# Value rounds, score dealing, block change and adjacency turning rearranged in a four-layer graph kernel

## What was changed

In wide steps the five value rounds of a step stand at units 3, 5, 7, 9 and 10, one each, where two stood at unit 10; in narrow steps rounds go in pairs, at units 5 and 9 and the last pair at unit 1 of the next step. The 24 scores of a wide step are dealt 2, 2, 1, 3, 1, 3, 1, 3, 1, 4, 3 over the units instead of 3, 2, 2, 2, 2, 3, 2, 2, 2, 2, 2. At a change of block, rows and tables are loaded in parts, each as soon as the old one has been read for the last time, and each part has a semaphore of its own. Layer 0 reads the adjacency once: each natural tile is summed by DVE and turned by PE, ACT copies it out, whole turned blocks are stored, and a product like that of layer 3 then runs over the turned blocks, two of them still resident and four loaded again, with the norm taken group by group. The core of the diff:

```diff
-        turned_block = [late[:, 0:TURNED_W].rearrange("p (c n) -> p c n", c=T),
-                        bigf[:, 0:TURNED_W].rearrange("p (c n) -> p c n", c=T)]
+        turned_block = [bigf[:, 0:TURNED_W].rearrange("p (c n) -> p c n", c=T),
+                        late[:, 0:TURNED_W].rearrange("p (c n) -> p c n", c=T)]
+        NAT = 4
+        natural = [*(bigf[:, TURNED_W + i * N:TURNED_W + (i + 1) * N] for i in range(NAT - 1)),
+                   late[:, TURNED_W:TURNED_W + N]]
...
-        TABLES = 17
+        TABLES = (48, 48, 48, 48, 48, 32)
 
         def block_number(kind, b):
 
             return b if kind is MAIN else MAIN.blocks + b
+
+        def first_of_block(s):
+
+            return isinstance(s.k, int) and s.k == 0 and s.j == 0
+
+        def rows_leave(s):
+
+            return isinstance(s.k, int) and s.k == LAST - 1 and s.j == 1 and next_block(s.kind, s.b)
+
+        def rows_left_until(kind, b):
+
+            return (MAIN.nt - 1) * b if kind is MAIN else (MAIN.nt - 1) * MAIN.blocks + (REST.nt - 1) * b
+
+        def wait_tables(eng, s, u):
+            e = u // 2
+            eng.wait_ge(tables_in[e], TABLES[e] * (block_number(s.kind, s.b) + 1))
+            settle(eng)
...
-                with eng.Fori(1, LAST) as k:
+                with eng.Fori(1, LAST - 1) as k:
                     body(Step(kind, b, k - 1, 1), heads_of(kind, b, k), heads_of(kind, b, k + 1), None)
+                body(Step(kind, b, LAST - 2, 1), heads_of(kind, b, LAST - 1), heads_of(kind, b, LAST), None)
...
         def old_rounds(before, u):
 
-            return (ROUNDS - 1,) if u == 0 else ()
+            if before.kind is MAIN:
+                return (ROUNDS - 1,) if u == 0 else ()
+            return (ROUNDS - 2, ROUNDS - 1) if u == 1 else ()
 
         def rounds_at(s, u):
 
-            return {3: (0,), 5: (1,), 7: (2,), 10: (3, 4)}.get(u, ())
-
-        def spread(n, u):
-
+            if s.kind is MAIN:
+                return {3: (0,), 5: (1,), 7: (2,), 9: (3,), 10: (4,)}.get(u, ())
+            return {5: (0, 1), 9: (2, 3)}.get(u, ())
+
+        def spread(s, n, u):
+
+            if s.kind is MAIN and n == MAIN.chunks:
+                return (0, 2, 4, 5, 8, 9, 12, 13, 16, 17, 21, 24)[u]
             return min(n, -(-u * n // UNITS))
...
+        ORDER = {0: (4, 5, 0, 1, 2, 3), 3: (0, 1, 2, 3, 4, 5)}
...
+            def load_natural(n):
+                r = rows_of(n)
+                sp.dma_start(natural[n % NAT][0:r, :], adj[n * P:n * P + r, :]).then_inc(natural_in[n % NAT], 16)
+
+            def pieces(b):
+                for c0, c1 in ((0, 6), (6, 12), (12, 18), (18, T - 1)):
+                    yield (adj_t[c0 * P:c1 * P, b * BW:b * BW + cols_of(b)].rearrange("(c p) n -> p c n", p=P), P, c0, c1)
+                yield adj_t[(T - 1) * P:N, b * BW:b * BW + cols_of(b)].unsqueeze(1), TAIL, T - 1, T
+
+            def store_turned(b):
+                for rows, r, c0, c1 in pieces(b):
+                    sp.dma_start(rows, turned_block[b % 2][0:r, c0:c1, 0:cols_of(b)]).then_inc(turned_out[b % 2], 16)
+
+            def load_turned(L, i, part):
+                b = ORDER[L][i]
+                for rows, r, c0, c1 in list(pieces(b))[part:part + 1 if part < 3 else None]:
+                    sp.dma_start(turned_block[i % 2][0:r, c0:c1, 0:cols_of(b)], rows).then_inc(turned_in[L][i % 2], 16)
...
-            for b in range(2, NB):
-                sp.wait_ge(rs_done, BT * (b - 1))
-                load_adj(b, rs_in)
-
-
-            for b in range(2):
-                sp.wait_ge(rs_done, T if b == 1 else BT * (NB - 1))
-                load_adj(b, gp[0]["adj"])
-            for b in range(NB):
-                cols = min(BW, N - b * BW)
-                for c in range(T):
-                    gc, r = b * T + c, rows_of(c)
-                    if kept_turned(c):
-                        sp.wait_ge(gp[0]["act"] if gc % 2 == 0 else gp[0]["dve"], gc // 2 + 1)
-                        sp.dma_start(adj_t[c * P:c * P + r, b * BW:b * BW + cols], aT[0:r, gc % 4, 0:cols])\
-                            .then_inc(turned_out[gc % 4], 16)
-                if b + 2 < NB:
-                    sp.wait_ge(gp[0]["tr"], T * (b + 1))
-                    load_adj(b + 2, gp[0]["adj"])
+            for n in range(T):
+                if n + NAT < T:
+                    sp.wait_ge(tile_turned, GROUPS * (n + 1))
+                    sp.wait_ge(rs_done, n + 1)
+                    load_natural(n + NAT)
+                if n % BT == BT - 1 or n == T - 1:
+                    sp.wait_ge(tile_kept, GROUPS * (n + 1))
+                    store_turned(n // BT)
+
+
+            for j in range(2):
+                sp.wait_ge(turned_out[j], 80 * (NB // 2))
+            for i in range(2, NB):
+                sp.wait_ge(sums_made[0], i - 1)
+                for part in range(4):
+                    load_turned(0, i, part)
...
             def step(before, s, n1, n3, fresh, more_values, rows_of_next=None):
-                if rows_of_next:
-                    sp.wait_ge(part_done, s.number + 2)
-                    settle(sp)
-                    load_rows(rows_of_next, [0])
                 if n1:
                     maxima_out(n1)
-                if rows_of_next:
-                    load_rows(rows_of_next, [1])
                 if n3:
                     load_max(n3)
+                if rows_of_next:
+                    early = s.kind.nt - 1
+                    if rows_of_next.kind.nt > early:
+                        sp.wait_ge(part_done, s.number + 2)
+                        settle(sp)
+                        load_rows(rows_of_next, [early])
                 if n1:
                     sp.wait_ge(kq_free, s.number + 1)
                     settle(sp)
                     load_exp(n1)
                     maxima_in(n1)
-                if rows_of_next:
-                    load_rows(rows_of_next, range(2, rows_of_next.kind.nt))
...
+                if after:
+                    for t in range(min(kind.nt - 1, ahead[0].kind.nt)):
+                        sp.wait_ge(rows_left, rows_left_until(kind, b) + t + 1)
+                        settle(sp)
+                        load_rows(ahead[0], [t])
                 s0, s1 = heads_of(kind, b, LAST)
                 step(Step(kind, b, LAST - 1, 1), s0, s1, ahead[1], fresh, False, ahead[0])
                 step(s0, s1, ahead[0], ahead[2], False, False)
                 if after:
+                    for e in range(5):
+                        sp.wait_ge(tables_left, 5 * block_number(kind, b) + e + 1)
+                        settle(sp)
+                        load_tables(ahead[0], e)
                     sp.wait_ge(tables_free, block_number(kind, b) + 1)
                     settle(sp)
-                    load_tables(ahead[0])
+                    load_tables(ahead[0], 5)
 
             s0, s1, s2 = Step(MAIN, 0, 0, 0), Step(MAIN, 0, 0, 1), Step(MAIN, 0, 1, 0)
...
+            pe.wait_ge(w_kept, len(w_jobs()))
+            pe.wait_ge(cleared, 3)
+            for n in range(T):
+                r = rows_of(n)
+                pe.wait_ge(natural_in[n % NAT], 16 * (n // NAT + 1))
+                for g in range(GROUPS):
+                    count = GROUPS * n + g
+                    if count >= 4:
+                        pe.wait_ge(tile_kept, count - 3)
+                    for c in range(4 * g, min(4 * g + 4, T)):
+                        mm = pe.transpose(psS[0:rows_of(c), count % 4, c % 4 * P:c % 4 * P + r],
+                                          natural[n % NAT][0:r, c * P:c * P + rows_of(c)], ident[0:r, 0:r])
+                    mm.then_inc(tile_turned, 1)
+
...
                 r = s.kind.rt
+                if first_of_block(s):
+                    wait_tables(pe, s, u)
...
                     for u in range(UNITS):
                         unit(s, u, turn)
-                        here = jobs[spread(len(jobs), u):spread(len(jobs), u + 1)]
-                        early = 2 if u == 0 else 1
+                        here = jobs[spread(s, len(jobs), u):spread(s, len(jobs), u + 1)]
+                        early = 2 if u == 0 and s.kind is MAIN else 1
                         for n, c in here[0:early]:
                             score(n, c, freed)
                         if before:
                             for rnd in old_rounds(before, u):
                                 if u == 0:
                                     pe.wait_ge(exp_done[before.j], UNITS)
-                                values(before, rnd)
+                                values(before, rnd, first_of_block(s) and rnd < ROUNDS - 1)
                         if rounds_at(s, u) and 0 in rounds_at(s, u):
                             pe.wait_ge(v_padded, turn + 1)
                         for rnd in rounds_at(s, u):
-                            if rnd == ROUNDS - 2:
+                            if u == UNITS - 1:
                                 pe.wait_ge(exp_done[s.j], UNITS - 1)
```

(161 more changed lines are left out.)

273 lines of the change are left out of this document (65 added, 208 removed).

## The program it belongs to

```python
def adj_product0(x, adj, W, b):
    a_hat = adj + eye(N)
    d = rsqrt(sum(a_hat, axis=-1))
    return relu(((a_hat * d[:, None] * d[None, :]) @ x) @ W + b)
...
def _L2_gnn_ref(x, spatial_encoding, edge_encoding, Wq, Wk, Wv, Wo):
    n, d = x.shape                      # 2708, 128
    h = Wq.shape[0] // d                # 8
    q = (x @ Wq.T).reshape(d, n, h)     # 128 heads
    k = (x @ Wk.T).reshape(d, n, h)
    v = (x @ Wv.T).reshape(d, n, h)
    a = jnp.einsum('dnh,dmh->dnm', q, k) * d ** (-0.5)
    a = a + spatial_encoding + edge_encoding      # both are adj
    a = jax.nn.softmax(a, axis=2)
    out = jnp.einsum('dnm,dmh->dnh', a, v)
    return out.reshape(n, h * d) @ Wo.T
...
x = _layernorm(x + layer0(x)); x = _layernorm(x + layer1(x))
x = _layernorm(x + layer2(x)); return _layernorm(x + layer3(x))
```

## The kernel as it stood

| What | us |
|---|---|
| Time, median of 3 runs | 14487.93 (14487.86 to 14506.92) |
| Profiled execution's own time | 14484.62 |
| Its span | 14482.8 |
| PE busy | 13404.9 (93%) |
| DVE busy | 12402.5 (86%) |
| ACT busy | 12329.7 (85%) |
| POOL busy | 4835.2 (33%) |
| Idle of ACT before the exponentials (L1119), most ended by PE's logits (L815) | 1211.2 |
| Idle of DVE before the maxima (L1423), most ended by PE's scores (L810) | 1522.7 |

### Its profile

How to read it: one execution, slowest core, us unless ns; L and a number is a source line. 1 busy time by engine, 2 the same in 40 slices (tenths; PEclk the granted TensorE clock), 3 DMA queues, 4 the chain that set the end, 5 groups by cost and what they waited for, 6 DMA issues and landing times. The chain is left out here.

```text
span 14482.8 us, 289919 instructions
## 1 busy us (share of the span) xinstructions
PE 13404.9 (93%) x87490; PEld 5763.1 (40%) x87490; DVE 12402.5 (86%) x39688; ACT 12329.7 (85%) x14237; POOL 4835.2 (33%) x9237
## 2 busy tenths in 40 slices
PE   5889999999999998999999899999989999899998
PEld 3333333333333333333333333333334444444445
DVE  3778888888888887888888788888879999799995
ACT  1679999988999998999999899999989999799994
POOL 0023333333333333333333333333333333333331
PEclk8889999999999999999999999999999999999999
DMA  6442222232222222222222222222223233323334
GB/s 270 162 113 60 60 60 60 59 72 68 55 54 55 54 55 80 55 55 55 55 55 55 80 55 55 55 55 54 54 73 74 74 74 74 83 74 74 74 74 142
DMA packets 1185411, 1071.50 MB, mean 74 GB/s; under 512 B 723066, under 2 KB 1019018, under 8 KB 1175786
## 3 DMA queue, kind: packets, MB, share of 16 engines
q1 hardware_dynamic: 1185318, 1070.34, 28.7%
HBM read 974.25 MB, written 107.16 MB: 75 GB/s over the span
## 5 line engine op out<-in xcount | busy, mean ns | idle before, releaser
L1423 DVE CUSTOM_DVE_ANT_0 arena<-psP,arena 128x452 f32<-128x452 f32 (+3 forms) x16896 | 9861.3, 621 | 1522.7 <-PE psP L810 1373.8
L1119 ACT ACTIVATE arena<-psS 128x1024 f32<-128x1024 f32 (+1 forms) x8448 | 7650.7, 916 | 1211.2 <-PE psS L815 1037.8
L815 PE MATMUL psS<-arena 75*128 75x512 bf16 (+1 forms) x16896 | 5289.3, 357 | 490.8 <-ACT psS L1097 464.7
L810 PE MATMUL psP<-arena 72*128 72x452 bf16 (+1 forms) x16893 | 5397.1, 361 | 297.3 <-DVE part_max L1423 284.7
L1097 ACT ACTIVATE psS<-arena 128x1024 f32<-128x1024 f32 (+1 forms) x4608 | 4271.9, 927 | 291.8 <-DMA arena<-adj_t 145.7
L847 PE MATMUL psO<-arena 128*32 128x512 f32 (+4 forms) x36864 | 4018.4, 523 | 0.0
L810 PEld LDWEIGHTS psP<-arena 72*128 72x128 bf16 (+1 forms) x16893 | 1748.5, 106 | 4019.8 <-DVE part_max L1423 2404.1
L1242 POOL TENSOR_TENSOR arena<-arena 9x512 f32<-9x512 f32 (+1 forms) x2304 | 2626.5, 1140 | 184.1
L1440 DVE TENSOR_TENSOR psS<-psS,arena 128x512 f32<-128x512 f32 (+1 forms) x3840 | 2425.8, 632 | 89.2 <-PE psS L815 89.0
L815 PEld LDWEIGHTS psS<-arena 75*128 75x128 bf16 x16896 | 1566.8, 99 | 1824.4 <-ACT psS L1097 1162.1
L837 PE MATMUL psS<-ident,arena 128*128 128x128 f32 (+1 forms) x14080 | 2122.6, 269 | 0.0
(11 more groups left out here) (131 smaller groups left out, 2589.5 us busy)
## 6 DMA issues: line engine op xcount, KB each, us to landing
arena<-k_parts SPq DMA_DIRECT2D x1536, 380.8 KB
arena<-q_parts SPq DMA_DIRECT2D x3072, 24.0 KB
arena<-v_tiles SPq DMA_DIRECT2D x768, 88.0 KB, 3.0
arena<-in_adj SPq DMA_DIRECT2D x20, 2708.0 KB, 12.8
arena<-in_adj SPq DMA_DIRECT2D x38, 1354.0 KB, 8.6
adj_t<-arena SPq DMA_DIRECT2D x105, 256.0 KB, 2.0
arena<-q_parts SPq DMA_DIRECT2D x1536, 15.5 KB
arena<-adj_t SPq DMA_DIRECT2D x15, 1536.0 KB
```

The source lines that it names most:

```text
L810: pe.matmul(psP[0:r, c % 3, 0:w], q_max[s.j][0:KQ, t * P:t * P + r], k_max[s.j][0:KQ, cc * CW:cc * CW + w], start=True, stop=True).then_in ...
L815: return pe.matmul(psS[:, pair(s.j, u) + x, 0:kind.w].rearrange("p (t n) -> p t n", t=kind.nt), k_exp[s.j][0:KQ + 3, c * P:(c + 1) * P], q ...
L1119: act.activation(probs[:, u, :, 0:w], psS[:, slot:slot + 2, 0:w], ACT.Exp, scale=2.0)\
L1423: dve.tensor_tensor_reduce(junk[0:r, c % 3, 0:w], psP[0:r, c % 3, 0:w], adj_rows[0:r, t, cc * CW:cc * CW + w], 1.0, LOWEST, ALU.add, ALU.m ...
```

## On the chip

Run time went down by 1.4%.

The kernel takes 14284.92 us (median, 14282.09 to 14290.08) against 14487.9 us, a ratio of 0.9858 with a 95% interval from 0.9841 to 0.9875: 203 us faster, within the forecast range and a little over half of the forecast gain. At 1.4% the gain is clear of the noise, but under the 2% that is called faster on this record; by that mark the outcome is "the same", to which the forecast gave a chance of 0.04.

What follows compares the result with a forecast made beforehand. PE was taken to bound the wide steps, only just. Gains of 155 us (wide), 90 (narrow), 85 (changes of block) and 35 (layer 0) sum to 365 us, giving about 14,120 us, between 13,920 and 14,350 us.

Steps and rivals of the forecast that it cites:

- Wide steps: 512 wide steps: moving one value round from unit 10 to unit 9 leaves 0.3 us gain per step, about 155 us.
- The first half of the argument: Wide steps: the moved round fills PE's 0.53 us gap before unit 10's logits; two single rounds cost 0.22 us more.
- The step that failed: Wide steps: three or four scores behind a round taken as even, since DVE has three buffers; could give back part.
- the way to lose that the forecast named: Wide steps: uneven dealing starves DVE, PE waits for score buffers; 0.6 us more per step, 307 us, about 14,585 us; thought unlikely.
- Narrow steps: 256 narrow steps: two more pairs of rounds, less some DVE waiting, leave about 0.35 us per step, 90 us.
- the 0.2 us per join: Narrow steps: a pair of rounds costs 1.32 us and a single one 0.76 us, so pairing saves 0.2 us per pair.
- Change of block: Five changes of block: PE works 2.07 of 20 us, 18 us lost; loading parts early saves about 85 us.
- Start: Layer 0: stream of transfers hardly shorter despite one adjacency reading saved; the norm now overlaps the product; 35 us.

## Looking back

### Why the prediction was right in direction and size range, and wrong in two of four terms

The main cause of the gain is the change of block: five times per run every engine had stood nearly still while tables of adjacency for the next block were loaded (PE was busy for 2.07 of 20 us), and DVE had waited for its rows before that. Loading each part as soon as its old content had been read for the last time, and waiting for each part by itself, took 169 of the 203 us. With the loads issued late again, 107 us of the gain were lost. Two other parts of the change worked against it: the uneven dealing of scores in the wide steps and the placing of the value rounds in the narrow steps. With even dealing the kernel took 14099.02 us, a ratio of 0.9721 to the kernel before instead of 0.9858.

- **Wide steps, forecast 155 us, measured 49 us.** The first half of the argument held and was too small. It said that moving one of the two value rounds from unit 10 to unit 9 fills PE's wait of 0.53 us for ACT's seed and costs 0.22 us, so 0.3 us remain. With the move and even dealing the step took 18.68 us instead of 19.13, so the move was worth 0.45 us. The wait went as forecast. What was mis-sized is the cost: PE's busy time per step rose by 0.08 us (18.14 to 18.22), not by the 0.22 us read from the rows of single rounds.
- The step that failed is the one that took the new dealing of scores as even, "since DVE has three buffers". It costs 0.36 us per step behind single rounds and 0.26 us with the pair put back, which leaves 0.09 us of the 0.45. PE is busy for the same 18.2 us per step with either dealing; what differs is how long it waits. Busy time (first number after 500.00, the window's line) and all waits of PE (us in total, times, longest) in 500 us, some 26 steps, of a wide block: in the kernel before, in the change with even dealing, and in the change:

```profile
5000.00:5500.00 500.00, 473.90 (x2982) 187.68 (x2983) 444.16 (x1439) 454.38 (x471) 177.90 (x312) 1.00 0.22 54
...
PE psS L815 <- ACT psS L1097: 14.3, 27, 0.5
...
PE psP L810 <- DVE part_max L1423: 11.8, 39, 0.3
```

```profile
5000.00:5500.00 500.00, 488.06 (x3061) 190.37 (x3057) 459.77 (x1475) 465.83 (x483) 184.24 (x324) 1.00 0.23 56
...
PE psP L859 <- DVE part_max L1451: 11.9, 40, 0.3
```

```profile
5000.00:5500.00 500.00, 478.48 (x2995) 186.84 (x2996) 446.98 (x1446) 454.97 (x473) 178.20 (x314) 1.00 0.22 56
...
PE psS L866 <- ACT arena L1154: 16.0, 26, 0.6
...
PE psS L866 <- PEq L927: 5.6, 13, 0.5
```

- Before, PE waited for two things in a wide step: 0.53 us for the seed, which the forecast saw, and 0.45 us for score buffers, which it did not count. The single round takes away the first. The uneven dealing takes away the second, but brings 0.83 us of waiting before logits: 0.61 us at unit 3 for an exponential, and the rest at the start of every other step, where the trace names no other engine. The logits of unit 0 stand on PE behind the seven scores dealt to units 9 and 10; ACT idles 0.89 us before their exponential, against 0.13 with even dealing.
- So the way to lose that the forecast named, that DVE starves and PE waits for score buffers, is not how the change lost. The forecast thought a loss unlikely "since it takes the whole moved round and more"; four fifths of the move's worth went. A second uneven dealing, with two scores at each of the last two units, did lose in that way: ACT's idle time moved from unit 0 to unit 4, PE waited 0.72 us per step for score buffers, and the step stayed at 19.06 to 19.09 us.
- **Narrow steps, forecast 90 us faster, measured 70 us slower.** The term had the wrong sign. It valued a pair of rounds by PE's rows alone (1.32 us instead of twice 0.76). PE's busy time per step did not fall (12.92 us before, 13.05 after), and its waits grew from 0.49 to 0.65 us. Behind one pair at unit 5 DVE idled 0.81 us and ACT 0.73 us. ACT's idle time per step rose from 1.31 to 1.73 us; 0.49 us of it now end with DVE's add for an odd unit, a wait that the kernel before does not show in its 500 us (us in total, times, longest, in 500 us of the change):

```profile
ACT arena L1154 <- DVE psS L1474: 18.9, 38, 0.7
```

- With the narrow steps' rounds and scores put back the step fell from 13.69 to 13.48 us; with the pairs in the middle kept and only the last one taken apart as before it rose to 14.20 us. So pairs in the middle of the step cost in both placings that were run: 0.21 us with the last pair at unit 1, and 0.72 us with its two rounds at units 10 and 0, close behind the pair at unit 9. How much of the 0.72 us is that crowding stays open. The remaining 0.07 us fit a wait for unit 9's exponential that the change put ahead of round 3; no run moved that wait back. In neither kind of step did PE's busy time show the 0.2 us per join that the forecast read from its rows.
- The Trainium skill states, on the page TensorE: Matmul & The Clock Gate, in Part 3 under the mechanism of packing, that matmuls start and end in program order without reordering. The timelines of this case agree: PE's rounds, scores and logits stand there in the order of the program, and in the wide steps of the kernel before DVE idled 1.50 us and ACT 0.59 us behind the pair:

```profile
5003.96 0.62 DVE L1423 CUSTOM_DVE_ANT_0 arena<-psP,arena 128x448 f32<-128x448 f32 x1 [1.50 <-PE psP L810]
...
5004.45 1.02 ACT L1119 ACTIVATE arena<-psS 128x1024 f32<-128x1024 f32 x1 [0.59 <-PE psS L815]
```

- **Change of block, forecast 85 us, measured 169 us.** The mechanism was right, the size was read from too little. The forecast took the 18 us that PE lost in one stretch of 20 us, where ACT waits for the tables. A second loss stands some 40 us earlier, where DVE waits for rows of the new block: around the change from the first to the second block two intervals between steps took 34.84 and 37.44 us instead of 19.14, so 34 us were lost. Windows of the kernel before (busy us of PE, PEld, DVE, ACT and POOL with counts, granted clock, share and GB/s of transfers):

```profile
3240.00:3260.00 20.00, 16.27 (x64) 4.94 (x62) 9.84 (x30) 8.98 (x9) 0.45 (x2) 0.65 0.69 249
...
3300.00:3320.00 20.00, 19.39 (x109) 7.92 (x113) 16.41 (x52) 16.56 (x19) 6.05 (x8) 0.87 0.21 54
```

- In the stretch of 3240 to 3260 us DVE is busy 9.84 of 20 us, about half of its share in a steady stretch; PE still shows 16.27 us, partly at the lower clock. The waits on transfers at this change fell from 18.1 us for tables and 14.2 us for rows to 0.7 us. With late loads and separate waits for each part they were 5.6 and 14.8 us. At the last change, between the narrow blocks, the early loads did less: DVE still waits 10.5 us for rows, and that block keeps 21 of the 50 us that it took beyond its steps.
- The Trainium skill, on the page Perfetto Trace Analysis, under DMA Optimizations, says that splitting transfers may let some start sooner and the whole complete sooner where the DMA engines are mostly idle. No run here shows it: the tables of a block are 17 transfers in the kernel before and in every later one. What the change splits is the waiting, which took the wait for the tables from 18.1 to 5.6 us with the loads still late; for the rows, which had a wait of their own for each tile before, that changed nothing (14.2 and 14.8 us).
- **Start, forecast 35 us, measured 52 us.** The first exponential comes at 761.1 instead of 812.8 us, and 48 us of this are won when layer 1 begins with its first transposes, here in the kernel before and after:

```profile
353.30 4.95 PE L711 MATMUL psS<-ident,xn 128*128 128x128 f32 x22 [20.19 <-DVE xn L1343]
```

```profile
305.13 4.96 PE L762 MATMUL psS<-ident,xn 128*128 128x128 f32 x22 [6.42 <-DVE xn L1373]
```

- PE waits 6.42 us for the norm instead of 20.19, so the norm group by group is worth about 14 us. The other 34 us are layer 0's product, which ends that much earlier; the forecast had taken its stream of transfers as hardly shorter and put its 35 us on the norm. No run took this part alone.

The sum of the terms was too large by 165 us: the wide and narrow terms promised 106 and 160 us too much, the change of block and the start 84 and 17 us too little. That the total kept within the range is in part luck: these errors have opposite signs and partly cancelled. The gain came out at 1.4%, where the forecast of 14,120 us meant 2.5%.

### What to carry to other kernels

A move on an engine that works in order is priced by that engine's waits, counted per step and by what ends them, before and after: in the wide steps such a count accounts for the 0.45 us gained and for the 0.36 us lost again, while the busy time hardly changed. A dealing that removes one wait can bring a longer one of another kind, and an idle time that is removed at one unit and comes back at another has not been removed. Whether rounds are better joined or split depended here on where they stand and not on what a block of them saves. A stall at a change of block is best measured as the block's whole time less its number of steady steps, since one window of the trace shows only part of it.

### What was unexpected of the hardware

A stall also cost clock. In the kernel before the granted clock was 0.65 in the stretch from 3240 to 3260 us and 0.61 from 3280 to 3300 us, where PE was busy 2.07 of 20 us, and still 0.87 from 3300 to 3320 us when PE was busy again; these are means over stretches that hold both the lower level (1.2 GHz, 0.5) and the full one. In the kernel before the lower level held for 10.2, 10.2 and 20.5 us around that change. In the kernel after, the stretches around the same change show 1.00 throughout; at the last change, where DVE still waits for rows, two stretches of 20 us from 12255 us on show 0.64 and 0.59. The mean over the profiled run rose from 0.979 to 0.986.

Two rounds of value products in one block took 1.92 us in wide steps and 1.32 us in narrow ones, single ones 1.07 and 0.76 us, so the join saves 0.2 us by these rows, whose ends are modelled. In PE's busy time per step 0.08 us of it showed in the wide steps, where one pair was taken apart, and nothing in the narrow ones, where two more were made.
